# Loading both lanes of x before the adjacency chunks, and multiplying x by u3 while the chunks arrive

## The chip, the cores and the metric

The kernel runs on all 8 cores of one Trainium2 chip, four cores on each of its two dies. Every core does the same work on its own two of the 16 graphs (its two "lanes"), and the cores do not talk to each other. The metric is the device time of one execution on the slowest core, in microseconds (us). Below, TensorE is PE in the profile's rows, VectorE is DVE, ScalarE is ACT, GpSimd is POOL and SyncE is SP.

## The reference

Four graph layers follow each other, each with a residual and a layer norm. Only the first bears on the change. It is a gated recurrence of five steps:

```python
def step(h, _):
    m_in = jnp.einsum('nm,bmd->bnd', in_matrix, h)      # both matrices are adj
    m_out = jnp.einsum('nm,bmd->bnd', out_matrix, h)
    av = jnp.concatenate([m_in, m_out], axis=-1)
    u3 = h @ u3_w.T + u3_b
    z = jax.nn.sigmoid(av @ w3_w.T + w3_b + u3)
    r = jax.nn.sigmoid(av @ w4_w.T + w4_b + u3)
    hv = jnp.tanh(av @ w5_w.T + w5_b + (r * h @ u5_w.T + u5_b))
    h = (1.0 - z) * h + z * hv
```

x is (16, 512, 128), adj is (512, 512), the weights are 128 x 128 or 128 x 256, all float32. The other three layers are a Chebyshev filter on adj, an attention masked by adj, and a Chebyshev filter on the scaled Laplacian of adj.

## The kernel before

**Tiling.** A core's two lanes are each cut into two halves of 256 nodes, which makes four units: units 0 and 1 are lane 0, units 2 and 3 are lane 1. Each unit has two PSUM banks, `bank0_u` and `bank1_u`. Every matrix is split into a high part and a low part (`adjT_hi` and `adjT_lo`, `w_hi` and `w_lo`, `t_hi` and `t_lo`), and a product is three matmul passes: high by high, low by high, high by low. The high part is a copy made on ACT, the low part a subtraction made on DVE or POOL.

**Stages.** `STAGES` lists what a unit goes through. X0 takes the unit's part of x: `X0 turn` transposes it on PE (two transposes of 128 columns), `X0 n_hi` and `X0 n_lo` make the two parts of the untransposed x, `X0 t_hi`, `X0 t_lo` and `X0 hT` the parts and a copy of the transposed x. Then come, for each of five steps, A (mix by adjT into bank1, then `m_hi`, `m_lo`), R (into bank0: u3 by x, then w4 by m; the r gate, r times h, its parts `q_hi`, `q_lo`), U (z gate, u5 by q, the new h) and T (transpose back). In the first step the mix is called A0 and is cut by the four 128-row chunks of adjT: `A in0` to `A in3` need `adjT_hi` of their chunk (two passes each), `A rest0` to `A rest2` and `A last` need `adjT_lo` (one pass each). That is 12 passes of 256 columns a unit, 48 in all; u3 by x is 3 a unit, 12 in all. None of these 60 needs the weights w.

**Order.** Each engine runs one fixed list. It is made on the host by `play()`, a list scheduler which takes durations from `OPS` and `SHARED`, arrival times from `ADJT_AT`, `U_AT`, `W_AT` and `ARRIVES`, and at each choice the smallest number of the tables `PLAN` and `SHARED_PLAN`. The tables set the order alone; the waits in the code keep it right. An engine does not pass over an instruction that waits.

**Loads.** SP issues all loads on one queue, in this order: x of lane 0, four chunks of adjT, u (u3 and u5), x of lane 1, w, biases, qk, adj, the late weights. ACT's `adjT hi` copies a chunk when it has landed and DVE's `adjT lo` subtracts. `keep warm` is a few matmuls of a tile of ones whose result nobody reads; PE begins with seven of these (`WARMING`). A matmul of ones shows as two instructions in the profile, a transpose and a pass of the mix as one.

Of the kernel before, what the change touches and what calls it, by code (L numbers as in the profile page):

```python
# [29 lines left out]
for step in range(STEPS):  # L30
# [8 lines left out]
PASS, TURN = 120, 165  # L39
# [55 lines left out]
    "R": [("R u3 hi", "pe", 2 * PASS, None, "n_lo t_hi hT_copied"),  # L95
# [30 lines left out]
    "Z": [("Z x", "pe", 400, None, "t_copied m_copied"),  # L126
# [22 lines left out]
ADJT_AT, U_AT, W_AT, BIASES_AT, QK_AT, LATE_AT = (5200, 6900, 7700, 8900), 9500, 12300, 12700, 13300, 21800  # L149
ARRIVES = {"X0 n_hi": (4300, 10400), "X0 turn": (4300, 10400)}  # L150
# [31 lines left out]
for c in CHUNKS:  # L182
# [10 lines left out]
    ("R u3 hi", 2): [("u lo", 0), ("qk lo", 0)], ("R w4 hi", 2): [("w lo", 0)], ("R w5", 2): [("w lo", 0)],  # L193
# [1043 lines left out]
```

## Time and profile before

| what | value |
|---|---|
| median of 3 runs | 141.18 us (141.04 to 141.41) |
| the profiled execution's own time | 141.21 us |
| its span on the slowest core (core 4) | 139.5 us |
| spans of the eight cores | 138.5 to 139.5 us |
| PE busy | 132.5 us, 95% |
| DVE, ACT, POOL busy | 102.5, 90.8, 53.7 us |
| DMA busy | from about 2 to 17 us; 4.86 MB in all |

The time is the span plus 1.7 us that lie outside the first and the last instruction. PE's list is the long one. Its busy share is near full from 10 us on, so what can be seen of a wait on PE lies in the first 10 us and behind its last matmul.

### The profile page before, as it was taken

The page shows a single profiled execution, that of the slowest core. Times are in us where ns is not written, and L with a number is a line of the kernel's source. Part 1 is how long each engine was busy: PE and PEld are TensorE (multiplying, and loading weights), DVE is VectorE, ACT ScalarE, POOL GpSimd, SP SyncE. Part 2 cuts the span into 40 slices and gives each one's busy share as a digit, 9 for nine tenths or more (in the row PEclk, how much of TensorE's full clock was granted, in tenths as well). Part 3 has the DMA queues.
Part 4 walks back from the last instruction along what each step waited for, and adds up shares of the span by engine and source line. Part 5 has one row for each costly group of instructions (what it writes and reads, how often), then busy time and mean ns, then how long its engine had stood idle before and what let it go on. Part 6 is the DMA issues. An engine that isn't in the chain of part 4 may idle for free.

```text
span 139.5 us, 3018 instructions; the slowest of 8 cores (138.5 to 139.5 us)
## 1 busy us (share of the span) xinstructions
PE 132.5 (95%) x1072; PEld 129.8 (93%) x1072; DVE 102.5 (73%) x332; ACT 90.8 (65%) x234; POOL 53.7 (38%) x73
## 2 busy tenths in 40 slices
PE   6989999999999999999999999999999999999950
PEld 6879999999999999999999899999999999999930
DVE  0478888699997869587999987384987985612673
ACT  3767799977686789999967833534697475324220
POOL 1000009969542279999324406320110261420241
PEclk9999999999999999999999999999999999999995
DMA  4999500000000510000000000000000000000112
GB/s 127 199 289 276 223 1 5 0 5 0 0 0 5 50 25 0 7 0 0 2 0 5 2 0 0 5 0 0 0 2 5 0 0 5 0 0 0 42 38 75
DMA packets 2991, 4.86 MB, mean 35 GB/s; under 512 B 544, under 2 KB 1312, under 8 KB 2976
## 3 DMA queue, kind: packets, MB, share of 16 engines
q1 hardware_dynamic: 2976, 4.66, 12.4%
q8 instruction: 9, 0.15, 0.5%
q14 instruction: 6, 0.05, 0.1%
HBM read 4.13 MB, written 0.53 MB: 33 GB/s over the span
## 4 chain that ended last, share of the span: by engine, by line
PE 82%; DVE 7%; DMA 4%; ACT 2%; issue 1%; SPq 1%; POOLq 1%; POOL 0%; DVEq 0%
PE bank L666 10%; PE bank L667 10%; PE bank L673 10%; PE bank L650 6%; PE bank L645 6%; PE bank L646 6%; PE bank L640 6%; PE bank L815 5%; DMA At_f<-adjT 4%; PE bank L727 4%; PE bank L762 3%; PE bank L761 3%; PE bank L767 2%; PE bank L803 1%; PE bank L656 1%; PE bank L659 1%
## 5 line engine op out<-in xcount | busy, mean ns | idle before, releaser
L1187 POOL TENSOR_TENSOR rstd<-rstd,neg_half 128x2 f32<-128x2 f32 x16 | 11.2, 699 | 40.0 <-DVE rstd L1092 40.0
L1183 POOL TENSOR_TENSOR t_lo<-hT,t_hi 128x256 fp32r<-128x256 f32 x16 | 11.8, 738 | 31.3 <-ACT t_hi L865 31.3
L666 PE MATMUL bank<-adjT_hi,n_hi 128*128 128x256 f32 x64 | 16.7, 286 | 0.0
L667 PE MATMUL bank<-adjT_lo,n_hi 128*128 128x256 f32 x64 | 16.5, 282 | 0.0
L865 ACT ACTIVATE n_hi<-bank 128x256 fp32r<-128x256 f32 x24 | 9.4, 390 | 8.7 <-PE bank L762 7.8
L673 PE MATMUL bank<-adjT_hi,n_lo 128*128 128x256 f32 x64 | 12.2, 287 | 0.0
L1021 DVE TENSOR_TENSOR n_lo<-bank,n_hi 128x256 fp32r<-128x256 f32 x24 | 10.1, 420 | 2.9 <-ACT n_hi L865 2.6
L666 PEld LDWEIGHTS bank<-adjT_hi,n_hi 128*128 128x128 f32 x64 | 12.1, 189 | 0.1
L667 PEld LDWEIGHTS bank<-adjT_lo,n_hi 128*128 128x128 f32 x64 | 12.2, 190 | 0.0
L645 PE MATMUL bank<-m_hi,w_hi 128*128 128x256 f32 x40 | 11.6, 293 | 0.0
L1021 DVE TENSOR_TENSOR q_lo<-bank,q_hi 128x256 fp32r<-128x256 f32 x24 | 10.1, 419 | 2.0 <-ACT q_hi L865 1.3
L640 PE MATMUL bank<-ident,hT 128*128 128x128 f32 x56 | 10.8, 274 | 0.3 <-ACT hT L914 0.3
L646 PE MATMUL bank<-m_hi,w_lo 128*128 128x256 f32 x40 | 11.1, 281 | 0.0
L650 PE MATMUL bank<-m_lo,w_hi 128*128 128x256 f32 x40 | 11.0, 289 | 0.0
L891 ACT ACTIVATE bank<-bank,bias 128x256 f32<-128x256 f32 x20 | 9.1, 457 | 2.3 <-PE bank L727 2.1
L865 ACT ACTIVATE q_hi<-bank 128x256 fp32r<-128x256 f32 x24 | 9.3, 386 | 2.1 <-DVE bank L1041 1.7
L895 ACT ACTIVATE v_buf<-bank,bias 128x256 f32<-128x256 f32 x20 | 9.4, 484 | 1.5 <-PE bank L650 1.5
L1021 DVE TENSOR_TENSOR m_lo<-bank,m_hi 128x256 fp32r<-128x256 f32 x20 | 8.2, 419 | 2.6 <-ACT m_hi L865 2.6
L884 ACT ACTIVATE bank<-bank,bias 128x256 f32<-128x256 f32 x20 | 9.1, 455 | 1.5 <-PE bank L650 1.2
L1041 DVE SCALAR_TENSOR_TENSOR bank<-bank,hT 128x256 f32<-128x256 f32 x20 | 8.6, 428 | 1.6 <-ACT bank L884 1.3
L673 PEld LDWEIGHTS bank<-adjT_hi,n_lo 128*128 128x128 f32 x64 | 9.5, 189 | 0.0
L1053 DVE SCALAR_TENSOR_TENSOR bank<-bank,v_buf 128x256 f32<-128x256 f32 x20 | 8.6, 431 | 1.0 <-ACT v_buf L895 0.5
(155 smaller groups left out, 481.0 us busy)
## 6 DMA issues: line engine op xcount, KB each, us to landing
At_f<-adjT SPq DMA_DIRECT2D x4, 256.0 KB, 6.3
A_f<-adj SPq DMA_DIRECT2D x1, 1024.0 KB, 10.9
late_raw<-late_w SPq DMA_DIRECT2D x1, 576.0 KB, 11.5
x_in<-x SPq DMA_DIRECT2D x2, 256.0 KB, 4.8
out<-x_nat SPq DMA_DIRECT2D x4, 128.0 KB, 1.7
w_raw<-w_w SPq DMA_DIRECT2D x1, 384.0 KB, 7.7
dinv_row<-dinv_scratch SPq DMA_DIRECT2D x1, 256.0 KB, 4.9
u_raw<-u_w SPq DMA_DIRECT2D x1, 128.0 KB, 6.6
```

What stands on the lines that cost most here:

```text
L640: mm = pe.transpose(bank0[u][:, c * P:(c + 1) * P], src(c), ident[:])
L645: pe.matmul(dst, w_hi[:, w, :], mv_hi, start=start, stop=False)
L646: pe.matmul(dst, w_lo[:, w, :], mv_hi, start=False, stop=False)
L650: return pe.matmul(dst, w_hi[:, w, :], mv_lo, start=False, stop=stop)
L666: pe.matmul(b1, n_hi[k][:, c, :], mat_hi[:, c, own], start=start and c == 0, stop=False)
L667: pe.matmul(b1, n_hi[k][:, c, :], mat_lo[:, c, own], start=False, stop=False)
L673: mm = pe.matmul(b1, n_lo[k][:, c, :], mat_hi[:, c, own], start=False, stop=c == C - 1)
L865: act.activation(dst, src, ACT.Copy).then_inc(sig[signal][u], 1)
L895: act.activation(v_buf[u][:], b1, ACT.Tanh, bias=bias[:, BV:BV + 1]).then_inc(sig["v_tanh"][u], 1)
L1021: dve.tensor_tensor(dst, src, hi.bitcast(F32), ALU.subtract).then_inc(sig[signal][u], 1)
L1183: pool.tensor_tensor(t_lo[k][:, own], hT[u][:], t_hi[k][:, own].bitcast(F32), ALU.subtract)\
L1187: pool.tensor_tensor(rstd[u][:, 1, :], rstd[u][:, 0, :], neg_half[:, 0:HC], ALU.pow)\
```

## The change

The load queue now begins with u, then x of both lanes, then the four chunks of adjT, then w. All eight transposes of x and the 12 passes of u3 by x now stand ahead of the mix, and the mix takes the units of both lanes at each chunk. To make room for that, `X0 turn` writes bank1 instead of bank0 (u3 by x goes to bank0 before the mix begins), so `A in0` of a unit has to wait until `X0 hT` has read bank1, and `X0 hT` comes behind `X0 t_lo`. `t_lo` is now computed from the bank instead of from `hT`. The product of q and k, which used bank0 of unit 3 early, moves behind the first step. One `keep warm` of three matmuls stands behind the first transposes instead of two of two. The scheduler's costs for a transpose (165 to 220) and for `Z x` (400 to 432) are changed too, and all numbers of `PLAN` and `SHARED_PLAN` are new, so the order differs to the end of the program.

```diff
-PASS, TURN = 120, 165
+PASS, TURN = 120, 220
...
-    "X0": [("X0 turn", "pe", TURN, "bank0", ""),
+    "X0": [("X0 turn", "pe", TURN, "bank1", ""),
...
-           ("X0 t_hi", "act", COPY, "t_hi", "bank0"),
-           ("X0 hT", "act", COPY, "hT_copied", "bank0"),
-           ("X0 t_lo", "dve", ELEM, "t_lo", "t_hi hT_copied")],
-    "A0": [("A in0", "pe", 2 * PASS, None, "n_hi@0 n_lo@0"),
+           ("X0 t_hi", "act", COPY, "t_hi", "bank1"),
+           ("X0 t_lo", "dve", ELEM, "t_lo", "t_hi"),
+           ("X0 hT", "act", COPY, "hT_copied", "t_lo")],
+    "A0": [("A in0", "pe", 2 * PASS, None, "n_hi@0 n_lo@0 hT_copied"),
...
-    ("R u3 hi", 2): [("u lo", 0), ("qk lo", 0)], ("R w4 hi", 2): [("w lo", 0)], ("R w5", 2): [("w lo", 0)],
+    ("R u3 hi", 2): [("u lo", 0)], ("R u3 hi", 6): [("qk lo", 0)], ("R w4 hi", 2): [("w lo", 0)], ("R w5", 2): [("w lo", 0)],
...
-    "adjT hi": (5442, 6900, 7700, 8900,), "adjT lo": (6114, 7572, 8372, 9572,), "biases": (13385,),
+    "adjT hi": (7306, 8354, 9300, 10200,), "adjT lo": (7978, 9026, 9972, 10872,), "biases": (13085,),
...
-    for u in range(HALVES):
-        nodes["keep warm", 0][2].append((u, at["X0 turn", 0]))
-        nodes[u, at["A in0", 1]][2].append(("keep warm", 0))
-        nodes["keep warm", 1][2].append((u, at["A rest0", 1]))
-        nodes[HALVES + u, at["X0 turn", 0]][2].append(("keep warm", 1))
-    nodes["qk", 0][2].append((QK_UNIT, at["X0 t_lo", 0]))
+    nodes["qk", 0][2].append((QK_UNIT, at["T n_lo", 4]))
+    for u in range(UNITS):
+        nodes[u, at["R u3 hi", 2]][2].append(("keep warm", 0))
+    nodes["keep warm", 0][2].append((1, at["X0 turn", 0]))
...
-FILLS = 2, 2
+FILLS = 3
...
-            sp.dma_start(x_in[0][:], x[0]).then_inc(x_loaded[0], 16)
+            sp.dma_start(u_raw[:], u_w).then_inc(u_loaded, 16)
+            for k in range(LANES):
+                sp.dma_start(x_in[k][:], x[k]).then_inc(x_loaded[k], 16)
...
-            sp.dma_start(u_raw[:], u_w).then_inc(u_loaded, 16)
-            sp.dma_start(x_in[1][:], x[1]).then_inc(x_loaded[1], 16)
...
+                if op == "A in0":
+                    wait("hT_copied")
...
-                    wait("hT_copied")
-                    low("t_lo", t_lo[k][:, own], hT[u][:], t_hi[k][:, own])
+                    dve.scalar_tensor_tensor(t_lo[k][:, own], b1, 2.0, t_hi[k][:, own].bitcast(F32),
+                                             ALU.mult, ALU.subtract).then_inc(sig["t_lo"][u], 1)
```

PE's list behind its opening matmuls of ones. `x_in0` and `x_in1` are x of lane 0 and 1, the digit behind `bank0_` or `bank1_` is the unit. Before:

```order
L640 MATMUL bank0_0<-ident,x_in0 128x128 x2
L640 MATMUL bank0_1<-ident,x_in0 128x128 x2
L624 MATMUL bank0_2<-ones 128x128
L624 MATMUL bank0_3<-ones 128x128
L659 MATMUL bank1_0<-adjT_hi,n_hi0 128x256
L660 MATMUL bank1_0<-adjT_hi,n_lo0 128x256
L659 MATMUL bank1_1<-adjT_hi,n_hi0 128x256
L660 MATMUL bank1_1<-adjT_hi,n_lo0 128x256
```

The same place now:

```order
L621 MATMUL bank0_2<-ones 128x128
L642 MATMUL bank0_0<-t_hi0,w_hi 128x256
L643 MATMUL bank0_0<-t_hi0,w_lo 128x256
L642 MATMUL bank0_1<-t_hi0,w_hi 128x256
L643 MATMUL bank0_1<-t_hi0,w_lo 128x256
L637 MATMUL bank1_2<-ident,x_in1 128x128 x2
L637 MATMUL bank1_3<-ident,x_in1 128x128 x2
L647 MATMUL bank0_1<-t_lo0,w_hi 128x256
L647 MATMUL bank0_0<-t_lo0,w_hi 128x256
L642 MATMUL bank0_2<-t_hi1,w_hi 128x256
L643 MATMUL bank0_2<-t_hi1,w_lo 128x256
```

Between the first transposes and the first mix pass there stood two matmuls of ones; there now stand three of ones, the u3 passes of all units and the transposes of lane 1, which stood behind the mix of lane 0.

ACT's list from its first instruction on x. Before:

```order
L869 ACTIVATE n_hi0<-x_in0 128x256 x2
L876 ACTIVATE hT0<-bank0_0 128x256
L876 ACTIVATE hT1<-bank0_1 128x256
L827 ACTIVATE adjT_hi<-At_f 128x512
L873 ACTIVATE t_hi0<-bank0_0 128x256
L873 ACTIVATE t_hi0<-bank0_1 128x256
L827 ACTIVATE adjT_hi<-At_f 128x512 x3
```

Now, from x of lane 1 on:

```order
L868 ACTIVATE n_hi1<-x_in1 128x256 x2
L872 ACTIVATE t_hi1<-bank1_2 128x256
L872 ACTIVATE t_hi1<-bank1_3 128x256
L875 ACTIVATE hT0<-bank1_0 128x256
L826 ACTIVATE adjT_hi<-At_f 128x512
L875 ACTIVATE hT2<-bank1_2 128x256
L875 ACTIVATE hT3<-bank1_3 128x256
L826 ACTIVATE adjT_hi<-At_f 128x512
L875 ACTIVATE hT1<-bank1_1 128x256
L826 ACTIVATE adjT_hi<-At_f 128x512 x2
```

The first chunk's copy stood behind four short copies of lane 0; it now stands behind the work on both lanes, and three copies of hT stand between the chunks.

PE's list where the weights w come in, now:

```order
L656 MATMUL bank1_1<-adjT_lo,n_hi0 128x256
L642 MATMUL bank0_2<-m_hi2,w_hi 128x256
L643 MATMUL bank0_2<-m_hi2,w_lo 128x256
L647 MATMUL bank0_2<-m_lo2,w_hi 128x256
L642 MATMUL bank0_0<-m_hi0,w_hi 128x256
```

All 48 mix passes of the first step stand ahead of the first pass of w4; before, ten of these 60 passes (six of the mix of unit 3 and four of u3 by x, all of lane 1) stood behind it and lay between the passes of w.

## Rows read from the trace of the kernel before

**Rows 1.** The page: the span, and busy time by engine.

```profile
span 139.5 us, 3018 instructions; the slowest of 8 cores (138.5 to 139.5 us)
...
PE 132.5 (95%) x1072; PEld 129.8 (93%) x1072; DVE 102.5 (73%) x332; ACT 90.8 (65%) x234; POOL 53.7 (38%) x73
```

**Rows 2.** PE's waits, whole span: waited for, us in total, times, longest.

```profile
...
PE bank L659 <- ACT adjT_hi L827: 0.6, 1, 0.6
PE bank L640 <- ACT hT L914: 0.3, 1, 0.3
```

**Rows 3.** Busy time in 20 to 134 us: length, PE busy, means.

```profile
sum 114.00, PE 113.88; mean PE 18.98
```

**Rows 4.** The chain of waits, 0 to 9 us: start, us, what.

```profile
1.69 6.18 DMA At_f<-adjT
...
7.89 0.64 ACT adjT_hi L827
...
8.57 0.38 PE bank L659
```

**Rows 5.** Loads of adjT (its tile At_f), us to landing.

```profile
DMA to landing us min/median/max: 3.0/6.3/6.6
```

**Rows 6.** Time line of SP: start, us, instruction.

```profile
1.21 1.85 SPq L591 DMA_DIRECT2D At_f<-adjT  x4
3.10 0.43 SPq L592 DMA_DIRECT2D u_raw<-u_w  x1
4.05 0.43 SPq L594 DMA_DIRECT2D w_raw<-w_w  x1
```

**Rows 7.** The page's DMA issues: KB each, median us to landing.

```profile
w_raw<-w_w SPq DMA_DIRECT2D x1, 384.0 KB, 7.7
...
u_raw<-u_w SPq DMA_DIRECT2D x1, 128.0 KB, 6.6
```

**Rows 8.** Time line of ACT: idle before and its releaser in brackets.

```profile
3.59 0.72 ACT L869 ACTIVATE n_hi<-x_in 128x256 fp32r<-128x256 f32 x2 [1.52 <-DMA x_in<-x]
...
10.46 0.73 ACT L869 ACTIVATE n_hi<-x_in 128x256 fp32r<-128x256 f32 x2 [0.20 <-DMA x_in<-x]
...
11.70 0.38 ACT L873 ACTIVATE t_hi<-bank 128x256 fp32r<-128x256 f32 x1
11.97 0.67 ACT L876 ACTIVATE hT<-bank 128x256 f32<-128x256 f32 x2
```

**Rows 9.** Time line of DVE, the parts of w.

```profile
12.80 0.55 DVE L950 TENSOR_TENSOR w_sum<-w_raw 128x384 f32<-128x384 f32 x1
...
14.32 0.55 DVE L957 SCALAR_TENSOR_TENSOR w_lo<-w_sum,w_hi 128x384 fp32r<-128x384 f32 x1
```

**Rows 10.** Time line of PE: first transposes, and matmuls of ones twice.

```profile
4.25 1.06 PE L640 MATMUL bank<-ident,x_in 128*128 128x128 f32 x4
5.11 1.06 PE L624 MATMUL bank<-ones 128*128 128x128 f32 x4
...
6.68 0.38 PE L660 MATMUL bank<-adjT_hi,n_lo 128*128 128x256 f32 x1
6.90 0.28 PE L659 MATMUL bank<-adjT_hi,n_hi 128*128 128x256 f32 x1
...
7.37 0.60 PE L624 MATMUL bank<-ones 128*128 128x128 f32 x4
```

**Rows 11.** Time line of PE, around the first pass of w4.

```profile
14.30 0.38 PE L628 MATMUL bank<-qk_raw 128*128 128x128 f32 x2
...
14.92 0.39 PE L645 MATMUL bank<-m_hi,w_hi 128*128 128x256 f32 x1
...
17.52 0.28 PE L645 MATMUL bank<-q_hi,w_hi 128*128 128x256 f32 x1
```

**Rows 12.** Time line of PE on cores 5 and 2: matmuls of ones.

```profile
4.86 0.61 PE L624 MATMUL bank<-ones 128*128 128x128 f32 x4
...
7.11 0.38 PE L660 MATMUL bank<-adjT_hi,n_lo 128*128 128x256 f32 x1
```

More of the change, by code:

```diff
@@ L94 @@
           ("A last", "pe", 2 * PASS, "bank1", "=A_lo0 =A_hi1 n_lo@1")] + MIXED_SPLIT,
-    "R": [("R u3 hi", "pe", 2 * PASS, None, "n_lo t_hi hT_copied"),
+    "R": [("R u3 hi", "pe", 2 * PASS, None, "n_lo t_hi"),
           ("R u3 lo", "pe", PASS, None, "=R_u3_hi t_lo"),
@@ L148 @@
 CHUNKS = range(4)
-ADJT_AT, U_AT, W_AT, BIASES_AT, QK_AT, LATE_AT = (5200, 6900, 7700, 8900), 9500, 12300, 12700, 13300, 21800
-ARRIVES = {"X0 n_hi": (4300, 10400), "X0 turn": (4300, 10400)}
+ADJT_AT, U_AT, W_AT, BIASES_AT, QK_AT, LATE_AT = (7300, 8200, 9300, 10200), 3700, 12000, 12400, 13000, 21800
+ARRIVES = {"X0 n_hi": (4400, 5900), "X0 turn": (4400, 5900)}
 SHARED = {}
@@ L315 @@
-    24: (89734, 87016, 95548, 97313), 28: (105417, 107319, 112370, 117149), }, "norm var_eps": {
-    20: (72274, 75863, 82101, 81974), 24: (90985, 88267, 96799, 99676), 28: (107959, 109468, 113926, 118705),
-    32: (129902, 126558, 133219, 132360), },
[82 rows of a table added]
+    23: (90095, 92319, 80799, 82127), 31: (126304, 129928, 118824, 119476), }, "norm moments": {
+    20: (82100, 82250, 72936, 75554), 24: (97461, 100052, 91025, 89845), 28: (114796, 119838, 108261, 109898),
+    32: (133688, 134547, 129298, 129853), }, "norm n_hi": { 20: (84515, 85362, 75037, 77814),
@@ new lines @@
+    28: (117237, 121710, 110795, 112705), }, "norm n_lo": { 20: (85184, 85884, 75514, 78291),
+    28: (117714, 122187, 111455, 113182), }, "norm normed": { 20: (83875, 84722, 74322, 77079),
+    24: (98693, 101511, 92564, 91372), 28: (116482, 121070, 110048, 112065), 32: (134920, 136112, 130738, 131930), },
+    "norm rstd": { 20: (82625, 83295, 73438, 76349), 24: (97963, 100554, 91834, 90611),
+    28: (115298, 120340, 109276, 110785), 32: (134190, 135382, 130008, 131200), }, "norm stats": {
@@ L318 @@
+    20: (81330, 81715, 72424, 74834), 24: (96949, 99540, 90513, 89333), 28: (114284, 119118, 107749, 109178),
+    32: (133176, 134035, 128528, 128913), }, "norm summed": { 20: (80535, 80995, 71754, 73987),
+    24: (96487, 98307, 90051, 88871), 28: (113517, 118351, 106509, 108411), }, "norm var_eps": {
+    20: (82400, 82527, 73213, 76124), 24: (97738, 100329, 91302, 90386), 28: (115073, 120115, 109051, 110560),
+    32: (133965, 134824, 129783, 130588), },
 }
 SHARED_PLAN = {
-    "adj hi": (22031, 22815, 23642, 24426,), "adj lo": (24900, 27680, 29800, 31880,),
@@ L321 @@
-    "adjT hi": (5442, 6900, 7700, 8900,), "adjT lo": (6114, 7572, 8372, 9572,), "biases": (13385,),
-    "degree": (28275, 31940, 34215, 35380,), "diagonal": (27020, 31220, 33300, 34660,), "dinv": (40072,),
-    "dinv row": (40172,), "keep warm": (4630, 7204,), "lap diagonal": (51782, 54672, 57562, 61082,),
-    "lap hi": (54408, 56995, 60656, 63601,), "lap lo": (59752, 61722, 64452, 65842,),
-    "lap rows": (50172, 52422, 55312, 58202,), "lap scaled": (53440, 56121, 59475, 62727,), "negative": (42083,),
[3 rows of a table removed]
+    "adj hi": (21889, 22579, 23406, 24190,), "adj lo": (24537, 28017, 30937, 33017,),
@@ new lines @@
+    "adjT hi": (7306, 8354, 9300, 10200,), "adjT lo": (7978, 9026, 9972, 10872,), "biases": (13085,),
+    "degree": (27377, 33344, 36289, 37224,), "diagonal": (26657, 32357, 35137, 35857,), "dinv": (40394,),
+    "dinv row": (40494,), "keep warm": (4840,), "lap diagonal": (52104, 55694, 59214, 62104,),
+    "lap hi": (54647, 58258, 62968, 65181,), "lap lo": (57884, 62744, 64774, 66164,),
+    "lap rows": (50494, 53444, 56334, 59854,), "lap scaled": (53415, 57290, 60543, 63488,), "negative": (41064,),
[3 rows of a table added]
@@ L622, in shared @@
                 if what == "keep warm":
-                    for n in range(FILLS[c]):
-                        pe.matmul(bank0[HALVES + n % HALVES][:, 0:P], ones[:], ones[:], start=True, stop=True)
+                    for n in range(FILLS):
+                        pe.matmul(bank0[n][:, 0:P], ones[:], ones[:], start=True, stop=True)
                 if what == "qk":
-                    pe.wait_ge(sig["t_lo"][QK_UNIT], 1)
+                    pe.wait_ge(sig["n_lo"][QK_UNIT], 2)
                     pe.wait_ge(qk_loaded, 16)
@@ L699, in emit @@
                         pe.wait_ge(u_lo_ready, 2)
-                        if u == QK_UNIT:
-                            pe.wait_ge(qk_lo_ready, 1)
-                    if at.j == 2:
-                        wait("hT_copied")
-                    wait("n_lo")
+                    if at.first(op, 6) and u == QK_UNIT:
+                        pe.wait_ge(qk_lo_ready, 1)
+                    if at.j > 2:
+                        wait("n_lo")
                     wait("t_hi")
@@ L871, in emit @@
                 if op == "X0 t_hi":
-                    wait("bank0")
-                    act.activation(t_hi[k][:, own], b0, ACT.Copy, scale=2.0).then_inc(sig["t_hi"][u], 1)
+                    wait("bank1")
+                    act.activation(t_hi[k][:, own], b1, ACT.Copy, scale=2.0).then_inc(sig["t_hi"][u], 1)
                 if op == "X0 hT":
-                    wait("bank0")
-                    act.activation(hT[u][:], b0, ACT.Copy, scale=2.0).then_inc(sig["hT_copied"][u], 1)
+                    wait("t_lo")
+                    act.activation(hT[u][:], b1, ACT.Copy, scale=2.0).then_inc(sig["hT_copied"][u], 1)
                 if op == "A m_hi":
```

24 lines of the change are left out of this document (6 added, 18 removed), and 170 rows, old and new, of tables (PLAN, SHARED_PLAN).

## The prediction

> **What bounds the kernel now.** I read the page's busy times first: PE works 132.5 of 139.5 us, DVE 102.5 and ACT 90.8 [rows 1]. So PE's list decides, and the question is where it stands still. The waits of PE name two places, 0.6 us for the copy of a chunk of adjT and 0.3 us late in the program [rows 2]; from 20 to 134 us PE is busy for 113.88 of 114.00 us [rows 3]. The reader is to see that nothing but the start can be gained. The chain of waits says what the start hangs on: the second chunk of adjT, issued at 1.69, lands after 6.18 us, at 7.87; ACT copies it, and PE goes on at 8.57 [rows 4]. Until then PE has done four transposes, six mix passes and matmuls of ones.
>
> The pace of PE comes from the time line: 22 passes start between 14.92 and 17.52, so one takes 0.118 us [rows 11].
>
> **What lands when.** The queue is read by bytes, since the change only permutes it. On core 4: 256 KB at about 3.57 (ACT's first copy of x starts at 3.59 behind a wait for that load [rows 8]); 512 KB at 1.21 + 3.0 = 4.2, the first chunk [rows 5, 6]; 768 KB at 7.87 [rows 4]; 1408 KB at 3.10 + 6.6 = 9.7, u; 1664 KB at 10.44, x of lane 1 [rows 8]; 2048 KB at 4.05 + 7.7 = 11.75, w [rows 6, 7]. The new order has u and x of lane 0 at 384 KB, between 3.57 and 4.2, I take 3.9; x of lane 1 at 640 KB, between 4.2 and 7.87, middle 6.05; the first chunk at 896 KB, between 7.87 and 9.7, by the share of bytes 8.25; the last at 1664 KB, 10.44; w at 2048 KB as before. So adjT's first chunk comes 4 us later and x of lane 1 some 4.4 us sooner.
>
> **The start, step by step.**
> 1. Transposes of lane 0 stay at 4.25, since the opening matmuls of ones last until then and x is there at 3.9. Four passes in 0.85 us, to 5.1 [rows 10].
> 2. Matmuls of ones: three, that is six instructions, where four took 5.11 to about 5.96. At 0.213 each they end at 6.4; at the pace of 7.37 (four in 0.60, 0.11 each) at 5.8 [rows 10]. They stand ahead of u3 and shift it.
> 3. Four u3 passes of units 0 and 1, then the transposes of lane 1. On core 4 the pass from 6.68 to 6.90 still takes 0.22 and from 6.90 they are short [rows 10]. So 6.4 plus two at 0.22 and two at 0.12 is 7.1; the transposes of lane 1 need four at 0.11 and end at 7.5. x of lane 1 (6.05) does not hold them.
> 4. ACT is a strict list. Behind those transposes it has `t_hi` of units 2 and 3 and `hT` of unit 0 ahead of the first chunk. Copies of this size start 0.27 apart (11.70, 11.97) [rows 8]: from 7.5 to 8.3. The chunk landed at 8.25, so this queue hides behind the load by nothing to spare. The copy takes 0.64 [rows 4]: first mix pass at 9.0.
> 5. 48 mix passes at 0.12 are 5.8 us. Chunks land 0.75 us apart and feed 12 passes, 1.4 us, each, so loads stop nothing after the first. But ACT puts `hT` of units 2 and 3 between the first two chunks and `hT` of unit 1 behind the second, and PE's `A in0` waits for each; I allow 0.2. The mix ends at 15.0.
> 6. w: landed at 11.75, its parts take 12.80 to 14.87 on DVE and ACT, 2.07 us [rows 9]. The last chunk lands at 10.44; its copy of 0.64 and a subtraction that I take as no longer than 0.8 end by 12.0, so w is split by 14.1, under cover of the mix by 0.9.
>
> Before, w4 starts at 14.92 with ten of the same 60 passes not done, 1.2 us, and with the product of q and k done, about 0.15 us [rows 11]. The level point, all 60 passes done and nothing else, is 14.92 + 1.2 - 0.15 = 15.95. Now 15.0. The start gains 0.95 us. Of the gain, eight transposes and twelve u3 passes, 2.3 us of work, now lie in time in which PE did matmuls of ones or stood; against it the mix starts later.
>
> **What is given back.** Before, the ten passes of lane 1 were filler between w4 and u5 of the first unit, 14.92 to 17.52 [rows 11]. This stretch holds the chain r gate, r times h, its two parts. Before, 22 passes filled it from the first pass of w4 to the first of u5, 2.60 us. Now the four units go abreast, and the list has 21 passes there, 2.5 us: 0.1 short, and any further slip is PE's. Further on the order is new everywhere. Before has 0.12 us of idle from 20 to 134 us, so no more can be gained there; for a loss the nearest row is the 0.6 us wait at 8.57 [rows 2, 3]. I take 0.3, with ends 0 and 0.9. The transposes and layer norms behind the last pass are the same pair of units' work and cost the same.
>
> **Sum.** Span 139.5 - 0.95 + 0.3 = 138.85. The time counts the slowest of eight cores, and core 4 was slowest by its late second chunk; step 2 holds every core, so I add 0.15: 139.0. With the 1.7 us outside the span, 140.7, against 141.21 for the profiled execution and 141.18 for the median of the runs shown.
>
> **TensorE's clock.** The same four instructions of ones take 1.06 us at 5.11 and 0.60 at 7.37 [rows 10], the paces of the 1.2 and the 2.4 GHz level, and what PE did before the rise were its opening matmuls of ones, the transposes and the first mix passes. On core 5 the short pace is there at 4.86, on core 2 a pass still takes 0.38 instead of 0.28 at 7.11 [rows 12]. So the moment differs by over 2 us between cores, and the change puts useful passes just there. Where it rises at 4.9, steps 2 and 3 end at 6.3 and the first chunk alone decides; where it rises at 7.3, step 3 ends 0.2 later, and ACT's queue ends at 8.5. The Trainium skill, "TensorE: Matmul & The Clock Gate", section "Part 1: The HAM clock gate (the "warmup" mystery)", says that the low clock is the default, that activity lifts it, and that the moment varies from run to run. By that rule, which the trace bears out between cores, some core is late in nearly every run and the gain would be nearer to 0.3 than to 0.5; this is a reason for the second case below.
>
> **Rivals.**
> - *The likeliest, 140.7 (0.42).* As summed. Own range 140.3 to 141.1.
> - *No difference, 141.1 (0.28).* The first chunk lands earlier than on core 4, as on a core whose loads run well, but PE's slow passes and ACT's queue end only at 8.5, so the mix starts no earlier; the slowest core keeps a level point of 15.5 and the new order loses the other 0.45. For it: steps 2 to 4 are tight. Against: core 4's load was late.
> - *All is kept, 139.9 (0.12).* The clock rises early, the first chunk comes at 7.9, the mix starts at 8.6, and nothing is given back: 141.2 - 1.3. For it: PE has no idle later. Against: the slowest of eight decides.
> - *Slower, 141.8 (0.18).* x of lane 1 lands late. It may land anywhere from 4.2 to 7.87, and before, the third block of 256 KB was the one that came late. If it lands after 7.0, PE's transposes of lane 1 wait, and behind them, on ACT, `t_hi` of units 2 and 3, `hT` of unit 0 and the copy of a chunk that may be there. From 7.0 on each 0.1 us of x is 0.1 us of the mix. At 7.87: transposes to 8.35, ACT's three copies to 9.3, copy 9.95, first mix pass 10.0 and level point 16.0: nothing gained. With the larger loss of the new order, 0.6, this gives 141.8. For it: rows 4. Against: one load of 256 KB fewer lies ahead of that point than ahead of 768 KB.
> That `hT` holds up the mix of three units is inside these cases: it costs at most the 0.27 a copy of step 4.
>
> **How the numbers follow.** Faster by over 0.3% (0.42 us, about what a measurement of this kernel can tell from no change): nearly all of the likeliest, 0.36, and all of the third, 0.12: 0.48. Slower by over 0.3%: 0.17 of the last and 0.03 of the second: 0.20. Within: the rest, 0.32. Range for 8 in 10: 139.8, the third case with its neighbours, to 141.7, which cuts half of the slower case.
>
> **What would show it.** The first mix pass near 9.0 us on the slowest core (right: 8.4 to 9.3; x of lane 1 late if ACT's `n_hi` of lane 1 starts after 7.0). Matmuls of ones until 6.4. No wait of PE between the first mix pass and w4 but short ones for `hT`. w4 at 14.9 to 15.2, and `w_lo` done before it. PE busy for over 113.5 of 114 us from 20 to 134. Wrong would be: a gain in PE's start that does not reach the span, a w4 that waits for w, or a last mix pass after 15.9.

## The result and the profile after

The changed kernel takes 143.03 us (median of five runs, 142.96 to 144.35); the kernel before, run beside it on the same chip, takes 141.41 (141.04 to 141.56). The ratio is 1.0145, with a 95% interval of 1.012 to 1.0171. It is 1.6 us slower where 140.7 and a gain were forecast, and outside the range of 139.8 to 141.7. Ratios leave out executions in which one die was disturbed and ran some per cent longer. The profiled execution of the changed kernel took 143.6 us, 0.6 above the median: its slowest core has a span of 141.9 us, and in three of the other four runs the slowest core had 141.2 or 141.3.

The page of the changed kernel (busy times, and PE's granted clock in 40 slices of 3.5 us), and then span and clock of five of its cores, as answers to [rows 1]:

```profile
span 141.9 us, 3010 instructions; the slowest of 8 cores (139.5 to 141.9 us)
...
PE 133.3 (94%) x1070; PEld 130.3 (92%) x1070; DVE 101.0 (71%) x332; ACT 89.3 (63%) x234; POOL 53.7 (38%) x73
...
PEclk9995999999999999999999999999999999999998
```

```profile
core 0: 139.5 us, clock 0.995
core 1: 141.9 us, clock 0.983
core 2: 141.8 us, clock 0.991
core 3: 139.9 us, clock 0.993
...
core 7: 141.7 us, clock 0.993
```

Before, all cores lay within 1.0 us of each other. Now they lie 2.4 us apart, and core 0 is no slower than the slowest core before. The metric takes the worst core, so the first question is what parts cores 0 and 3 from cores 1, 2 and 7.
**Four cores up to the mix and to w4.** The time line of PE (start, time, line, tiles, idle time before and its releaser). Core 0:

```profile
4.92 0.68 PE L637 MATMUL bank<-ident,x_in 128*128 128x128 f32 x4 [0.46 <-DMA x_in<-x]
...
9.19 0.35 PE L659 MATMUL bank<-adjT_hi,n_hi 128*128 128x256 f32 x1
...
15.07 0.30 PE L642 MATMUL bank<-m_hi,w_hi 128*128 128x256 f32 x1
```

Core 2:

```profile
6.38 1.12 PE L637 MATMUL bank<-ident,x_in 128*128 128x128 f32 x4 [1.92 <-DMA x_in<-x]
7.29 1.49 PE L621 MATMUL bank<-ones 128*128 128x128 f32 x6
...
9.43 0.68 PE L637 MATMUL bank<-ident,x_in 128*128 128x128 f32 x4
...
11.47 0.36 PE L659 MATMUL bank<-adjT_hi,n_hi 128*128 128x256 f32 x1
...
17.35 0.29 PE L642 MATMUL bank<-m_hi,w_hi 128*128 128x256 f32 x1
```

Core 1:

```profile
4.61 0.66 PE L637 MATMUL bank<-ident,x_in 128*128 128x128 f32 x4 [0.33 <-DMA x_in<-x]
...
7.84 0.50 PE L647 MATMUL bank<-t_lo,w_hi 128*128 128x256 f32 x2
10.08 0.35 PE L659 MATMUL bank<-adjT_hi,n_hi 128*128 128x256 f32 x1 [1.75 <-ACT adjT_hi L826]
...
11.88 0.41 PE L660 MATMUL bank<-adjT_hi,n_lo 128*128 128x256 f32 x1
...
14.22 0.28 PE L659 MATMUL bank<-adjT_hi,n_hi 128*128 128x256 f32 x1
...
17.45 0.29 PE L642 MATMUL bank<-m_hi,w_hi 128*128 128x256 f32 x1
```

Core 3:

```profile
5.98 0.66 PE L637 MATMUL bank<-ident,x_in 128*128 128x128 f32 x4 [1.52 <-DMA x_in<-x]
...
9.65 0.35 PE L659 MATMUL bank<-adjT_hi,n_hi 128*128 128x256 f32 x1
...
15.52 0.29 PE L642 MATMUL bank<-m_hi,w_hi 128*128 128x256 f32 x1
```

The reader is to see four things. First, PE waits for x of lane 0 (L637, `<-DMA x_in<-x`), where before it did on no core: 0.46 us on core 0, 1.92 on core 2. Only on core 4, where x landed at 4.54, is the wait too short to show. Second, on core 2 PE then works without a pause and at half pace (six instructions of ones take 1.49 us, 0.83 on core 1) until 9.4, so it comes to the mix at 11.47. The first chunk of adjT had landed there at 7.29, but ACT's copy of it stands behind the work on lane 1 and begins only at 10.73. Third, core 1 had the high clock at 4.61, stood for 1.75 us before the mix, and runs from 10.8 to 14.2 at half pace in the middle of the mix: some 16 passes at 0.21 us instead of 0.12, 1.5 us. Core 7 is like core 2: its transposes start at 5.92 and its w4 at 17.20. Fourth, core 3 parts the clock from the late load. Its x came as late as core 7's and its PE had stood as long (1.52 us, 1.46 on core 7), but its clock had risen meanwhile: the four transposes take 0.66 us where core 7's take 1.11, the mix starts at 9.65 where core 7's starts at 11.33, and the span is 139.9 against 141.7.

**The part behind w4.** All 60 passes are done when w4 starts, so its start can be set against the span: 139.5 - 15.07 = 124.4 on core 0, 141.9 - 17.45 = 124.45 on core 1, 141.8 - 17.35 = 124.45 on core 2. Before, core 4 had its level point at 15.95 and a span of 139.5: 123.55. The other cores have 124.4 to 124.5 after and 123.45 to 123.6 before, so the later order costs 0.8 to 1.0 us on every core, whatever its start was. Where they go shows in the number of instructions that PE starts in a stretch. PE from 20 to 24 us and from 20 to 130 us on core 0 (busy time and count, granted clock, DMA share, GB/s), before and then after:

```profile
20.00:24.00 4.00, 4.00 (x35) 1.00 0.01 4
20.00:130.00 110.00, 109.94 (x917) 1.00 0.04 4
```

```profile
20.00:24.00 4.00, 3.90 (x32) 1.00 0.01 4
20.00:130.00 110.00, 109.83 (x912) 1.00 0.02 4
```

PE is busy in both, yet five instructions fewer begin in 110 us, 0.6 of the 0.9 us at the pace of 0.118, and three of them are missing in the 4 us from 20 on. The weight loads, PEld, which overlap less, show the same: 108.53 us busy in 20 to 130 before and 107.97 after. Where the other 0.3 us lie is not shown. Busy time hides this: a pass shows as 0.28 us though one can start every 0.12, so gaps of under 0.16 us between starts leave no idle time. That is why [rows 3] looked full before, too.

**The loads.** DMA by half microseconds on core 7 of the changed kernel, and on core 4 of the kernel before:

```profile
3.00:3.50 0.50, 0.50 (x4) 1.00 1.88 242
3.50:4.00 0.50, 0.50 (x4) 1.00 1.56 61
4.00:4.50 0.50, 0.46 (x3) 1.00 0.00 0
4.50:5.00 0.50, 0.00 (x0) 1.00 0.20 78
5.00:6.00 1.00, 0.08 (x1) 1.00 1.07 397
```

```profile
4.00:4.50 0.50, 0.50 (x5) 1.00 0.94 336
4.50:5.00 0.50, 0.50 (x4) 1.00 1.58 107
5.00:6.00 1.00, 1.00 (x6) 1.00 0.89 131
```

Bytes don't arrive evenly. In the changed kernel the last column falls to 61, 0 and 78 GB/s at 3.5 to 5 us; before, it falls to 107 and 131 at 4.5 to 6, where 336 came just ahead. Before, this pause came when x and the first chunk were in or nearly in. Now it falls on x of lane 0, which stands behind u.

### The profile page after: what moved, and what is told of

It reads as the page before. It is cut to its first block, busy times and chain, and to the rows that moved or that the text cites. A ratio compares the mean times of both kernels' runs of the same rounds, so it can differ in the third digit from the quotient of the medians.

```text
span 141.9 us, 3010 instructions; the slowest of 8 cores (139.5 to 141.9 us)
## 1 busy us (share of the span) xinstructions
PE 133.3 (94%) x1070; PEld 130.3 (92%) x1070; DVE 101.0 (71%) x332; ACT 89.3 (63%) x234; POOL 53.7 (38%) x73
## 4 chain that ended last, share of the span: by engine, by line
PE 89%; DMA 5%; DVE 1%; SPq 1%; issue 1%; POOLq 1%; POOL 0%; ACT 0%; DVEq 0%
PE bank L666 11%; PE bank L673 11%; PE bank L667 11%; PE bank L647 7%; PE bank L642 7%; PE bank L643 7%; PE bank L637 6%; DMA At_f<-adjT 5%; PE bank L814 5%; PE bank L726 5%; PE bank L761 3%; PE bank L760 3%; PE bank L766 2%; PE bank L659 2%; PE bank L660 2%; PE bank L656 2%
## 5 line engine op out<-in xcount | busy, mean ns | idle before, releaser
L864 ACT ACTIVATE m_hi<-bank 128x256 fp32r<-128x256 f32 x20 | 7.5, 384 | 7.5 <-PE bank L656 4.0
L637 PE MATMUL bank<-ident,hT 128*128 128x128 f32 x56 | 10.7, 275 | 0.3 <-ACT hT L913 0.3
L647 PE MATMUL bank<-m_lo,w_hi 128*128 128x256 f32 x40 | 10.6, 287 | 0.0
L883 ACT ACTIVATE bank<-bank,bias 128x256 f32<-128x256 f32 x20 | 8.7, 449 | 1.2 <-PE bank L647 1.2
```

Source lines behind the costliest of these rows:

```text
L637: mm = pe.transpose(bank[u][:, c * P:(c + 1) * P], src(c), ident[:])
L647: return pe.matmul(dst, w_hi[:, w, :], mv_lo, start=False, stop=stop)
L864: act.activation(dst, src, ACT.Copy).then_inc(sig[signal][u], 1)
```

## The experiments

All times are compared with the kernel before on the same chip in the same call. The expectations name theories: A, that TensorE's clock rises late or falls again; B, that the loads arrive late; C, that the new later order costs; P and Q, what the pause of the loads hangs on; D, E and F are told in their texts.

**x_first: x of lane 0 ahead of u, in the changed kernel.**

```diff
+            sp.dma_start(x_in[0][:], x[0]).then_inc(x_loaded[0], 16)
             sp.dma_start(u_raw[:], u_w).then_inc(u_loaded, 16)
-            for k in range(LANES):
-                sp.dma_start(x_in[k][:], x[k]).then_inc(x_loaded[k], 16)
+            sp.dma_start(x_in[1][:], x[1]).then_inc(x_loaded[1], 16)
```

> The changed kernel with one load moved: x of lane 0 ahead of u, so that the queue is x of lane 0, u, x of lane 1, adjT, w. Theory A (the clock): what made the change slow is that x of lane 0 landed at 4.5 to 6.3 us behind u, PE stood after its opening matmuls, and on some cores its clock stayed at the lower level until 9 to 10 us. Then x of lane 0 lands by 4.2 us, PE goes on without a break, every core is at the upper level by 7.5 us, and the time falls from 143.0 to about 141.7. Theory B (the loads): what costs is that the first chunk of adjT lands at 7.3 to 9.9 us; the bytes ahead of it are the same, so the time stays at 143.0. In both, PE still loses about 2.0 us between 20 and 130 us, as the changed kernel does.

Measured: 141.54 us against 141.38, ratio 1.0017 (0.999 to 1.0045). With two loads swapped, nothing is left of the loss that this measurement can tell from no change: theory A's 141.7, not theory B's 143.0. Its core 4:

```profile
4.25 1.06 PE L637 MATMUL bank<-ident,x_in 128*128 128x128 f32 x4
...
6.61 0.60 PE L637 MATMUL bank<-ident,x_in 128*128 128x128 f32 x4
...
8.58 0.36 PE L659 MATMUL bank<-adjT_hi,n_hi 128*128 128x256 f32 x1
...
14.48 0.30 PE L642 MATMUL bank<-m_hi,w_hi 128*128 128x256 f32 x1
```

The transposes start at 4.25 with no wait, as forecast for the changed kernel, the clock is high by 6.6, and w4 comes at 14.48, on core 0 at 15.49. The spans of these cores are 138.9 and 139.9: both stand 124.4 us behind w4, as in the changed kernel. Over the eight cores the transposes start at 4.25, w4 comes at 14.48 to 15.76, 15.0 in the mean, and all spans stand 124.4 to 124.6 behind it. In the kernel before, the level points, w4's start and 1.05 us, lie at 15.1 to 16.0, 15.5 in the mean. So with x in time the start gains 0.5 us in the mean and 0.2 between the slowest cores, and the order behind it takes more than that.

**warm12: twelve opening matmuls of ones instead of seven, in the changed kernel.**

```diff
-WARMING = 7
+WARMING = 12
```

> The changed kernel with 12 instead of 7 opening matmuls of ones, loads as in the change. Theory A (the clock): PE is busy until 5.4 to 6.4 us whatever x of lane 0 does, so no core stays at the lower level past 7.5 us; the slowest core falls from 141.9 to about 140.2 and the time to about 141.9, although the first transposes begin up to 1.5 us later. Theory B (the loads): nothing that the loads set is changed, and later transposes can only hurt: 143.0 to 143.5.

Measured: 142.39, ratio 1.0064 (1.0046 to 1.0082), where the changed kernel has 1.0145, though the loads are untouched and the transposes start later (5.2 to 6.4 on all cores). That is theory A's way, 0.5 us short of its 141.9, and against theory B. No core stays at the low clock or falls back to it, and the slowest span is 140.4. The useless work fills the wait for x.

**before_u_first: u ahead of x of lane 0, in the kernel before.**

```diff
+            sp.dma_start(u_raw[:], u_w).then_inc(u_loaded, 16)
             sp.dma_start(x_in[0][:], x[0]).then_inc(x_loaded[0], 16)
...
-            sp.dma_start(u_raw[:], u_w).then_inc(u_loaded, 16)
```

> The kernel before with one load moved: u ahead of x of lane 0. Theory A (the clock): x of lane 0 lands at 4.5 to 6.3 us instead of 3.5 to 4.2, PE stands after 4.25 us, on two or three of eight cores the clock rises only at 9 us or later, and the time goes from 141.4 to about 143. Theory B (the loads): x and the chunks of adjT come later by the 128 KB of u, 0.3 us, and the time by as much: 141.7.

Measured: 142.85, ratio 1.0089 (1.0059 to 1.0119). This one load, in an otherwise old kernel, makes three fifths of the loss. Core 5, span 141.1:

```profile
5.81 0.66 PE L640 MATMUL bank<-ident,x_in 128*128 128x128 f32 x4 [1.50 <-DMA x_in<-x]
6.30 0.61 PE L624 MATMUL bank<-ones 128*128 128x128 f32 x4
7.63 0.58 PE L659 MATMUL bank<-adjT_hi,n_hi 128*128 128x256 f32 x1 [0.72 <-ACT adjT_hi L827]
...
9.08 1.05 PE L624 MATMUL bank<-ones 128*128 128x128 f32 x4
...
10.94 0.28 PE L659 MATMUL bank<-adjT_hi,n_hi 128*128 128x256 f32 x1
```

The same matmuls of ones take 0.61 us at 6.30 and 1.05 at 9.08: the high clock was there and went after PE had stood for 1.50 and 0.72 us. Cores 4 and 5, which fell like this, have 141.0 and 141.1, core 1, whose clock rose only at 10.7, has 140.5, and the other five 139.3 to 139.7.

**before_warm2: two opening matmuls instead of seven, in the kernel before.**

```diff
-WARMING = 7
+WARMING = 2
```

> The kernel before with 2 instead of 7 opening matmuls of ones: PE is done with them at about 2 us and stands until x comes at 3.5 to 4.2 us. No load and no useful work changes. Theory A (the clock): the rise comes later than 7.3 us on several cores, and each us at the lower level costs up to 0.5 us: about 142.5. Theory B (the loads): the start waits for adjT anyway: 141.4, no change.

Measured: 141.54, ratio 1.0006 (0.9989 to 1.0024). The clock rises late here too, at 6.9 to 10, and it costs nothing: up to then PE has little to do, since it waits for chunks anyway. Theory A as written down, about 142.5, missed here. So a late rise alone is no loss. It is one where useful passes stand in its way, as the u3 passes do in the changed kernel.

**Other ways to load.** In the kernel before, adjT's first two chunks as one load of 512 KB; chunks 1 and 3 issued from ACT's queue; and u behind x of lane 0 with lists of its own (in the first, the copy of the second chunk waits for the same load):

```diff
-            for c in range(C):
+            sp.dma_start(At_f[:, 0:2, :], adjT_rows[:, 0:2, :]).then_inc(adjT_loaded[0], 16)
+            for c in range(2, C):
```

> The kernel before with the first two chunks of adjT as one load of 512 KB; the first chunk's copy then waits for both. Theory P (the pause goes with the count of loads: the third one starts late whatever its size): both chunks land by about 5.5 us, where the second landed at 6.2 to 7.9, and the time falls to about 140.8. Rival (it goes with bytes or with time): the load lands at 6.2 to 7.9 like the second chunk before, the first chunk is late by 2 us and the time is 141.4 to 141.8.

```diff
-            for c in range(C):
+            for c in (0, 2):
...
+                for c in (1, 3):
+                    act.dma_start(At_f[:, c, :], ...).then_inc(adjT_loaded[c], 16)
```

> The kernel before with the second and the fourth chunk of adjT issued by ACT instead of SP, ahead of its table load. Theory Q (the pause lies in SP's queue): the loads of the other queue go on while it stands, the second chunk lands before 6 us, and the time falls to about 140.7. Rival (it lies in the transfer itself or in what both queues share): chunks land as before or in another order, 141.2 to 141.8.

```diff
             sp.dma_start(x_in[0][:], x[0]).then_inc(x_loaded[0], 16)
+            sp.dma_start(u_raw[:], u_w).then_inc(u_loaded, 16)
```

> The kernel before with the load order x of lane 0, u, adjT, x of lane 1, w, and with lists of its own: u3 by x of lane 0 stands where PE did matmuls of ones, the rest is moved by some places. Theory A (the clock) and the loads: x of lane 0 is in time, u lands at 4.3, the first chunk of adjT at about 6.4 instead of 4.5, the second at 7.2, the start keeps its length and 0.7 us of u3 passes lie in idle time; 140.6 to 140.9. Rival: the pause of the loads behind the second one moves the chunks later by more than u's bytes, and the time is 141.4 or more.

Measured: 143.5 (1.0165, 1.0126 to 1.0203), 144.88 (1.0237, 1.0204 to 1.0271) and 142.95 (1.0107, 1.0084 to 1.013). The first two are above what either theory of their texts allowed; the third fits its rival, 141.4 or more. None settles what the pause hangs on: the 512 KB landed at 5.4 to 5.7 on four cores and at 6.9 to 7.3 on the other four, and with two queues some cores had x itself only at 5.1 to 6.3. But the first split the cores by clock once more. Those with the late load stood 1.7 to 2.2 us for it, and three of the four fell to half pace (141.0 to 141.3); the fourth, core 0, had a load as late, at 7.26, but its clock rose in the middle of the wait, at 6.7, and stayed, and it has 140.2. Spans of two cores, then PE on core 6:

```profile
core 6: 141.0 us, clock 0.976
core 7: 138.6 us, clock 0.998
```

```profile
4.83 0.61 PE L625 MATMUL bank<-ones 128*128 128x128 f32 x4
7.60 0.39 PE L660 MATMUL bank<-adjT_hi,n_hi 128*128 128x256 f32 x1 [2.15 <-ACT adjT_hi L828]
...
8.92 1.06 PE L625 MATMUL bank<-ones 128*128 128x128 f32 x4
```

The same kernel with five matmuls of ones in place of two ahead of the chunk:

```diff
-FILLS = 2, 2
+FILLS = 5, 2
```

> two_chunks_one_load (143.5 us) with five instead of two matmuls of ones ahead of the first mix pass; nothing else moves. Theory A (the clock): there PE stood up to 2 us between its ones and the mix, three of eight cores fell to the lower level at 8 to 9.5 us for 3.4 us, and those were the slow ones; with the gap filled, no or fewer cores fall, and the time is 141.7 to 142.3. Rival: the slow cores are slow because their load came at 7.1 us; more ones change nothing or cost up to 0.3: 143.5.

Measured: 141.83, ratio 1.0037 (1.0021 to 1.0053), no core falls back to the low clock at the start, slowest span 140.0. That is core 2, whose load landed at 7.17; in two_chunks_one_load it landed at 7.15 on the same core, and the span was 141.3. Three matmuls whose result nobody reads give 1.7 us back. With warm12 this shows theory A for cores that stand for a load and then have useful passes to do; before_warm2 is its limit.

**The later order.** Eight kernels keep the load order of their parent and give all engines other fixed lists (hundreds of numbers, not shown). In the four of x_first the lists differ only from about 14.5 us on. In the others they differ already in the start, ACT's from 4.7 us and PE's from 7 to 9 us in those of the kernel before, though two of the texts speak of the same start, so these four test the whole order. The first four: x_first_reordered and x_first_order2 are x_first with two such lists, u_second_order2 is u_second, before_order2 the kernel before.

> x_first (the changed kernel with x of lane 0 loaded first) with the same loads and the same lists up to about 14.5 us, and other lists behind that: instructions moved by some places so that PE meets fewer waits by a sum with the durations of the trace. Theory C (the order): x_first starts 0.4 us better than before and comes out even because its later order loses 2.0 us between 20 and 130 us where before loses 1.15. Then this one loses 1.2 to 1.5 and the time falls below x_first by 0.4 to 0.7, to about 141.0. Rival: the 2.0 us are not waits of the order but come with the clock or with units that go abreast, and stay: 141.5.

> x_first again with the same loads and the same lists up to about 14.5 us and other lists behind that, this time with GpSimd's long operations kept from standing back to back where VectorE needs the layer norm (which cost x_first_reordered 0.6 us at 105 us). Theory C (the order): PE's loss between 20 and 130 us falls from 2.0 to 1.0 to 1.3 us, and the time from 141.5 to about 140.9. Rival: the loss belongs to units that go abreast since the start and can't be ordered away: 1.6 us or more, 141.5.

> u_second with other lists, without the 1.1 us stall at 105 us that its lists brought. The start is that of u_second (7.2 to 8.4 us unused at 20 us, before 7.1 to 8.0). Theory C: the loss from 20 to 130 us falls from 2.1 to about 1.0 and the time from 142.95 to about 141.3. Rival: its time came from the loads, and stays above 142.

> The kernel before with its own loads and lists moved by some places by the same means. If the later order is worth what theory C says, before's 1.15 us of loss between 20 and 130 us falls to 0.6 to 0.9 and the time to about 141.0. Rival: before's order is at its floor, 141.3.

Measured: 141.74 (1.0026, 0.9999 to 1.0054), 142.03 (1.0047, 1.0022 to 1.0072), 141.52 (1.0026, 1.0 to 1.0052) and 140.91 (0.9974, 0.9953 to 0.9994). The last beats both kernels: a better order is worth 0.4 us without any change of loads. u_second_order2 came within 0.2 us of its 141.3, so what u_second had lost, 142.95, lay for the most part in its lists and not in its loads. The two of x_first missed by 0.7 and 1.1 us. In x_first_reordered one stall of 0.5 us at 104 us is part of it. In x_first_order2 it is VectorE's `v_lo` at 65.63, 1.63 us long on core 4, and PE waits 0.42 and 0.28 us at 67.65 and 68.31. VectorE, then GpSimd beside it:

```profile
65.63 1.63 DVE L922 TENSOR_TENSOR v_lo<-late_raw,v_hi 128x128 fp32r<-128x128 f32 x1
```

```profile
65.56 1.55 POOL L1118 TENSOR_TENSOR A_f<-At_f,dinv_row 128x512 f32<-128x512 f32 x1
```

VectorE's instruction is done only when GpSimd's is. Two more, of x_first and of the kernel before, with lists that keep such instructions apart, as far as that was foreseen:

> The changed kernel with x of lane 0 loaded ahead of u (order x of lane 0, u, x of lane 1, adjT, w), everything before about 14.5 us in its own order, and new lists of all engines behind that, in which VectorE's and GpSimd's instructions that touch SBUF stand apart. Theory C (x_first gains 0.4 us at the start against the kernel before and gives it back since its later order lets PE stand 2.0 us from 20 to 130 us, where the kernel before lets it stand 1.15): with stalls of about 1.0 us from 20 to 130 us this kernel takes 140.8 to 141.0 us, 0.3 to 0.5 below the kernel before. Theory D (a different order only moves the stalls, and the four units that go abreast leave PE no filler): the stalls stay at 1.8 to 2.1 us and the time at 141.3 to 141.7. A stall of over 0.5 us in one place, where VectorE waits beside a GpSimd instruction, would show that the port is what the order has to mind; the time is then 141.3 or more with the rest of the stalls near 0.9.

> The kernel before with its own loads and start, and its later lists made by the same search as those of the run beside it. Theory C: PE stands about 0.9 us from 20 to 130 us instead of 1.15, and the time is 140.8 to 141.1. Against the run beside it, it tells what the new start is worth once both orders are as good: 0.4 us if the 0.4 us that x_first gained by 20 us are kept to the end, nothing if they are not (then both take the same within 0.15 us).

Measured: 142.35 (1.006, 1.0039 to 1.0082) and 142.99 (1.0121, 1.0082 to 1.0161). Both miss by theory C's numbers, and both by the same thing. Core 3 of before_order3, VectorE, GpSimd and PE:

```profile
103.08 2.46 DVE L1049 TENSOR_SCALAR x_nat<-x_nat,moments,rstd 128x128 f32<-128x128 f32 x2
```

```profile
101.72 3.74 POOL L1115 TENSOR_TENSOR lapT_lo<-A_f,lapT_hi 128x512 fp32r<-128x512 f32 x3
```

```profile
105.59 0.44 PE L592 MATMUL bank<-ident,x_nat 128*128 128x128 f32 x2 [1.24 <-DVE x_nat L1049]
```

Two normalising instructions that take 0.6 us elsewhere (one has a median of 0.341) take 2.46 beside three of GpSimd's in a row, and PE stands 1.24 us. Whether the one causes the other was tested by moving GpSimd's instructions. In before_order4 two of the three stand earlier and nothing else is changed; in x_first_order4 one chunk's `lapT_lo` on GpSimd and its `lapT_hi` on ACT stand later (the numbers are entries of the lists: 963, 968, 973 in the first and 972 in the second are `lap lo`, 971 is `lap hi`, 700 to 703 are GpSimd's `rstd` instructions, and "..." marks where a line is cut):

```diff
-        602, 615, 614, 958, 701, 700, 702, 703, 963, 968, 973, 804, ...
+        602, 615, 614, 958, 963, 701, 700, 968, 702, 703, 973, 804, ...
```

> before_order3 with GpSimd's list alone changed: of the three lapT_lo in a row at 101.7 to 105.5 us, two stand earlier (near 88.7 and 93.5 us) and one stays. In before_order3 on core 3 VectorE's normalising pair took 2.46 us at 103.08 beside them and PE stood 1.24 us. Theory E: the pair takes 0.6 to 1.1 us (the one lapT_lo that stays may still meet it by its end), PE's wait there falls to 0 to 0.3, the spans fall from 140.1-140.4 to 138.9-139.4 and the time to 140.7 to 141.1. Theory F: no change, 142 or the same spans. Beside x_first_order4 it also tells what the new start is worth with good orders behind both: 0.4 us by theory C.

```diff
-        601, 600, 613, 612, 967, 969, 702, 703, 700, 972, 701, 806, ...
+        601, 600, 613, 612, 967, 969, 702, 703, 700, 701, 972, 806, ...
...
-        738, 726, 971, 727, 750, 712, 754, 751, 736, 755, 724, 770, 774, 771, ...
+        738, 726, 727, 750, 712, 754, 751, 736, 755, 724, 770, 774, 971, 771, ...
```

> x_first_order3 with one chunk's pair of copies of the scaled Laplacian, ACT's lapT_hi and GpSimd's lapT_lo, moved in their lists from 98 us to about 105, where VectorE has no normalising step beside them. In x_first_order3 on core 3 VectorE's two normalising instructions took 1.68 us at 98.80 instead of 0.60 beside GpSimd's 0.69 and 1.27 us, and PE stood 1.05 us for their result at 100.53. Theory E (GpSimd's instruction holds VectorE's): these two take 0.6 us again, the wait at 100.5 is gone, the spans are 1.0 us below those of x_first_order3 (138.3 to 138.8 where those were 139.0 to 139.8) and the time is 140.2 to 140.8, below every kernel so far. Theory F (those instructions of VectorE were long for another reason, their own queue or data): the wait stays and the time is that of x_first_order3, 141.3 to 141.6.

Measured: before_order4 140.96, ratio 0.9982 (0.996 to 1.0003), where before_order3 had 1.0121; spans 138.1 to 139.2 where they were 140.1 to 140.4. x_first_order4 141.17, ratio 1.0 (0.9978 to 1.0023), where x_first_order3 had 1.006. Core 3 of before_order4, the same two places of VectorE and GpSimd:

```profile
103.59 0.59 DVE L1049 TENSOR_SCALAR x_nat<-x_nat,moments,rstd 128x128 f32<-128x128 f32 x2
```

```profile
94.09 1.28 POOL L1115 TENSOR_TENSOR lapT_lo<-A_f,lapT_hi 128x512 fp32r<-128x512 f32 x1 [1.60 <-ACT lapT_hi L805]
...
102.54 1.29 POOL L1115 TENSOR_TENSOR lapT_lo<-A_f,lapT_hi 128x512 fp32r<-128x512 f32 x1 [0.28 <-ACT lapT_hi L805]
```

0.59 us, and the wait of PE is gone. Theory E holds: moving two GpSimd instructions, each the same work as before, took 1.4% off. The Trainium skill, "SBUF — State Buffer", section "Who interferes with whom", says that VectorE and GpSimd share a pair of ports, that a VectorE instruction with two SBUF inputs contends for it with a GpSimd instruction that reads SBUF, and a `tensor_scalar` in a two-port mode with any of GpSimd's, and that the one that comes second blocks until the first is finished. The rows agree: 1.63 us for a `v_lo` that begins 0.07 us behind GpSimd's 1.55, and 2.46 for a pair of which each met one of the three. x_first_order4 came out 0.4 to 1.0 us above what was expected of it. Its part behind w4 shrank as theory C says, to 123.5 to 124.2 over the cores; core 5, span 138.5, and its first w4 pass:

```profile
14.96 0.29 PE L594 MATMUL bank<-m_hi,w_hi 128*128 128x256 f32 x1
```

138.5 - 14.96 = 123.5, against 124.4 in x_first and 123.55 in the kernel before. But its start is no better than x_first's: w4 at 14.96 to 15.62, 15.2 in the mean, against 14.48 to 15.76 and 15.0, and the slowest core is 139.3.

## Why the prediction was wrong

- **Step 1 failed.** "x is there at 3.9" and so the transposes stay at 4.25: x of lane 0 landed at 4.5 to 6.3, and on four of eight cores at 5.6 or later. The reading "the queue is read by bytes, since the change only permutes it" put 384 KB between two points of one core on a straight line. There is no line there: the rate falls for about a microsecond once the first loads are done, in the changed kernel to 0 to 40 GB/s, and where it falls depends on what the first loads are. x_first and before_u_first show both ways that this one swap is the larger part of the loss.
- **The clock was taken as a matter of 0.2 us.** The prediction let it rise between 4.9 and 7.3, as before. It said what PE did before the rise and not that the change alters it: with x late PE stands for up to 1.9 us first, and cores 2, 6 and 7 rise at 9.0 to 10.0, core 1 falls again for the mix. The price is 1.5 us on core 1 by its 16 slow passes. The Trainium skill, "TensorE: Matmul & The Clock Gate", section "HAM oscillation — how this bites in real kernels", tells of waits for data that send the clock down again; core 1 here and core 5 of before_u_first show it after waits of 1.75 and of 1.50 and 0.72 us. It spoke against the change and was read for the rise only. Where the clock rose in the middle of such a wait it stayed up, on core 3 of the changed kernel (1.52 us) and on core 0 of two_chunks_one_load (1.79). And core 1 gives the price in the profiled run; in three of the five runs no core was above 141.3, and which of late x, late rise and late chunk made these is not shown.
- **Steps 2 and 3** were right where step 1 was: on core 4 of x_first the passes of lane 0 and the transposes of lane 1 end at 7.2, forecast 7.5. On core 2 of the changed kernel they end at 10.1.
- **Step 4**, the first mix pass at 9.0: 9.19 to 11.47. It held on core 0. On core 1 it was the chunk, whose copy starts at 9.36 (landing forecast at 8.25). On cores 2 and 7 the chunk was early, at 7.29 and 7.25, but PE's transposes of lane 1 came late and at half pace, and ACT's list behind them released the copy only at 10.73 and 10.60: the queue of which the step says that it "hides behind the load by nothing to spare".
- **Steps 5 and 6** held: from the first mix pass to w4 there are 5.9 us on cores 0 and 2 (forecast 6.0), and w was never waited for. On core 1 they are 7.4, the slow clock.
- **The start's gain, 0.95,** has its 15.0 on core 0 (w4 at 15.07) and on core 4 of x_first (14.48). But it is counted from core 4 of the kernel before, whose second chunk was the latest of eight; its 15.95 (14.92 + 1.2 - 0.15 is 15.97) stands against 15.1 to 15.8 on the other seven. Core by core, x_first shows 0.5 in the mean. So even with x in time the gain was put at about twice its size.
- **What is given back** was put at 0.3 with an end at 0.9; it is 0.8 to 1.0 on every core, 0.9 in the mean. It lies at the term's bound, its value did not hold. The reason given for a small value, "before has 0.12 us of idle from 20 to 134 us", counted idle time of an engine whose records overlap; five fewer starts in 110 us don't show in it. Nor is it so that "nothing but the start can be gained": before_order2 gains 0.4 us by its lists alone. The stretch from w4 to u5, where the prediction looked for it, held (21 passes in 2.6 us on core 0); a good third of the loss lies in 20 to 24 us, behind it. That it comes from the four units going abreast is argued, not shown; x_first_order4, with the start of x_first and other lists behind it, has 0.3 to 0.9 us back.
- **The rival "slower, 141.8"** looked at x of lane 1. The load that decided was x of lane 0, one place ahead. What the rival says did happen on one core: on core 4 x of lane 1 landed at 7.96, PE stood 0.89 us for it, and w4 came at 16.01 (the rival's level point is 16.0).
- **The rival "no difference"** had the mechanism of cores 2 and 7, an early chunk behind slow passes and ACT's queue, but let the queue end at 8.5.

Summed over the slowest core, from core 4 before: start -0.95 as forecast, +2.45 by core 1's w4 at 17.45 in place of 15.0, give-back +0.9: 139.5 + 2.4 = 141.9, the span of core 1.

Not settled: what the pause of the loads hangs on (count, bytes or time of the first loads), and why core 1's and core 6's first chunks came at 9.33 and 9.95 us where the others' came at 7.25 to 8.88. A start with x first and a good later order was not shown to beat the old start with a good order: x_first_order4 has 141.17, before_order4 140.96 and before_order2 140.91, with intervals that overlap.

## What to carry to other kernels

The load that the first useful work waits for goes first, ahead of anything that "also fits": one 128 KB load in front is the difference between ratios of 1.0145 and 1.0017 here, and matmuls of ones that hold up TensorE's clock take half of it back (1.0064). Where a wait of a microsecond or more can't be helped, fill it with matmuls that nobody reads, and look at every core's clock in the stretch behind it. A full busy bar of PE is no proof that nothing is lost: compare counts of instructions in equal stretches, or the time from a common point to the end. And a changed order is looked at for VectorE's SBUF instructions that come to stand beside GpSimd's long ones.

## What the runs showed of the hardware that was not expected

- The granted clock falls back after it has risen: on cores that had the high level, waits of PE of 1.5 to 2.2 us were followed by a stretch at 1.2 GHz in the mix, 10.8 to 14.2 us on core 1. Where it rose during the wait it stayed, as on core 3, which stood 1.52 us.
- A late rise costs nothing where PE waits for loads anyway (before_warm2: 0.9989 to 1.0024).
- A VectorE `tensor_scalar` of 0.34 us took 1.3 us beside GpSimd's in before_order3 and 1.42 in x_first_order3, and a `tensor_tensor` of two SBUF inputs, 0.34 us elsewhere, 1.63.
- Loads slow down for 0.5 to 1.5 us after the first two or three: to 0 to 37 GB/s in 4 to 4.5 us on all cores of the changed kernel, to 8 to 127 in the slowest half microsecond of each core of the kernel before.
